# A residual regrouped inside SBUF by 32x32 block transposition, with a smaller first group and another engine issuing the packed loads

### Which function is being tuned?

```python
# x: (2, 4096, 4096) f32; mask: one bit for each 32x32 block of weight
w_masked = weight * block_mask            # 4096 x 4096
x = layernorm(x + x @ w_masked.T)
w = (unpack4bit(weight_packed) - zero_point) * scale   # 4096 x 4096
x = layernorm(x + x @ w.T + bias)
```

### Which lines change?

The second copy of x in HBM (`xn`) is gone. The host permutes the channels in x, the first weights and the mask, so that partition p holds the channel chunks of index 4 * (p % 32) + p // 32. After the casts of x, four instructions on VectorE transpose 32x32 blocks of 32-bit words (pairs of bf16 columns) from `xbuf` into `hbuf`; each eviction adds the PSUM tile to what lies there, in place. The first group has three v instead of four, and all its masks are loaded ahead of x. The two weight loads of a v are split by chunks c instead of by blocks, so that the first 16 matmuls can start after one of them. Mask and packed buffers are three instead of two. ScalarE issues the packed loads, each right after the cast that frees its buffer.

```diff
-    NV0 = 4
+    NV0 = 3
...
-    t_xn = nc.dram_tensor("xn", [C, 2, 128, HW], F32, kind="ExternalInput")
...
+            for i in range(2 * NV0):
+                load_mask(i)
+            for g in range(NCG):
+                if g == NCG - 2:
+                    load_mask(2 * NV0)
+                    load_mask(2 * NV0 + 1)
                 load_x(g)
-                load_w(g)
-            for v in range(NV0, C):
+                load_w0(g)
+            load_w(NV0, 0)
+            load_w(NV0, 1)
+            for v in range(NV0 + 1, C):
                 load_mask(2 * v)
-                load_w(NCG + 2 * (v - NV0))
                 load_mask(2 * v + 1)
-                load_w(NCG + 2 * (v - NV0) + 1)
-                load_xres(2 * (v - NV0))
-                load_xres(2 * (v - NV0) + 1)
...
             transpose_h(0)
-            load_packed(1, 0)
-            load_packed(1, 1)
             load_rows(0)
             load_rows(1)
             transpose_h(1)
...
+            def regroup_x(h, q):
+                e.wait_ge(s_xc, NCG)
+                o = C * HW // 2 * h + 128 * q
+                pat = [[C * HW, 128], [1, 128], [HW // 2, C]]
+                e.transpose(bass.AP(h_i, o, pat), bass.AP(x_i, o, pat)).then_inc(s_rt, 1)
+
             def evict(i):
                 v, h = vh[i]
                 e.wait_ge(s_g1, i + 1)
-                e.wait_ge(q_xr[i % 4], 16 * (i // 4 + 1))
-                e.tensor_tensor(ht(h, v), ps[bank1(v, h)][:, 0:HW],
-                                f32_at(RB_XR + 2048 * (i % 4), HW), ALU.add).then_inc(s_ev, 1)
+                e.wait_ge(s_rt, 2 * h + 2)
+                e.tensor_tensor(ht(h, v), ps[bank1(v, h)][:, 0:HW], ht(h, v),
+                                ALU.add).then_inc(s_ev, 1)
...
+            regroup_x(0, 0)
+            regroup_x(0, 1)
+            regroup_x(1, 0)
+            reduce_mask(2 * NV0 + 2)
+            regroup_x(1, 1)
+            reduce_mask(2 * NV0 + 3)
...
+                e.wait_ge(s_bm, 2 * v + 2)
                 for j in range(2):
...
-                    for b in range(2):
-                        src = f32_at(RB_WR + 8192 * (w % 3) + 4096 * b, 1024
+                    for b in range(4):
+                        src = f32_at(RB_WR + 8192 * (w % 3) + 2048 * b, 512
                                      ).rearrange("p (c n) -> p c n", n=32)
...
+            def load_packed(i):
+                if i < 3:
+                    e.wait_ge(s_red, 2 * C)
+                else:
+                    e.wait_ge(s_cast, i - 2)
+                e.dma_start(out=i32_at(RB_MR + 8192 * (i % 3), 2048),
...
-                e.copy(slab4(k), i32_at(RB_MR + 8192 * (i % 2), 2048)).then_inc(s_cast, 1)
+                e.copy(slab4(k), i32_at(RB_MR + 8192 * (i % 3), 2048)).then_inc(s_cast, 1)
+                if i + 3 < 8 * NCH:
+                    load_packed(i + 3)
...
                 for c in range(C):
+                    if h == 0 and c % 16 == 0:
+                        e.wait_ge(s_wf, NCG + 2 * (v - NV0) + c // 16 + 1)
                     g1(v, c, h)
```

More of the change, by code:

```diff
@@ L30, in build_program @@
     t_xk = nc.dram_tensor("xk", [NCG, 128, 4 * SC], F32, kind="ExternalInput")
-    t_xn = nc.dram_tensor("xn", [C, 2, 128, HW], F32, kind="ExternalInput")
-    t_w0 = nc.dram_tensor("w0", [NCG, 128, 2048], F32, kind="ExternalInput")
+    t_w0 = nc.dram_tensor("w0", [NCG, 128, 512 * NV0], F32, kind="ExternalInput")
     t_w1 = nc.dram_tensor("w1", [C - NV0, 2, 128, 2048], F32, kind="ExternalInput")
@@ L65, in build_program @@
         hst = hbuf.bitcast(F32)
+        x_i = xbuf.bitcast(I32)
+        h_i = hbuf.bitcast(I32)
         ps = [E(nc.psum_tensor("ps%d" % i, [128, HW], F32)) for i in range(8)]
-        RB_WM, RB_WR, RB_MR, RB_XR = 0, 32768, 57344, 73728
+        RB_WM, RB_WR, RB_MR = 0, 32768, 57344
         def f32_at(byte, n):
@@ L119, in sqb, with junk @@
             return acc[:, 2 * SC + HW * (i % 2): 2 * SC + HW * (i % 2 + 1)]
-        def junk(i):
-            return bf_at(RB_XR + 4096 + 1024 * (i % 4), HW)
-        mbs = f32_at(RB_XR + 2048, HW)
+        def junk(t):
+            return bf_at(8192 + 2048 * t, HW)
+        mbs = tmp(3)
         def idx(v, h):
@@ L142, in build_program @@
         q_x = [sem("q_x%d" % i) for i in range(4)]
-        q_m = [sem("q_mask%d" % i) for i in range(2)]
+        q_m = [sem("q_mask%d" % i) for i in range(3)]
         q_w = [sem("q_w%d" % i) for i in range(3)]
-        q_xr = [sem("q_xres%d" % i) for i in range(4)]
-        q_pk = [sem("q_packed%d" % i) for i in range(2)]
+        q_pk = [sem("q_packed%d" % i) for i in range(3)]
         q_bc = [sem("q_rows%d" % i) for i in range(2)]
@@ L154, in build_program @@
         s_xc = sem("s_x_cast")
+        s_rt = sem("s_x_regrouped")
         s_wf = sem("s_w_masked")
@@ L183, in load_mask @@
             def load_mask(i):
[L184 to L187, removed]
+                if i >= 3:
+                    e.wait_ge(s_red, i - 2)
+                e.dma_start(out=i32_at(RB_MR + 8192 * (i % 3), 2048),
+                            in_=t_mk.ap()[i // 2, i % 2]).then_inc(q_m[i % 3], 16)
             def load_x(g):
@@ L193, in load_x, with load_w0, load_w @@
                             in_=t_xk.ap()[g]).then_inc(q_x[g % 4], 16)
[L195 to L198, removed]
-                e.dma_start(out=f32_at(RB_WR + 8192 * (i % 3), 2048),
[L200 to L218, removed]
+            def load_w0(g):
+                if g >= 3:
+                    e.wait_ge(s_wf, g - 2)
+                e.dma_start(out=f32_at(RB_WR + 8192 * (g % 3), 512 * NV0),
+                            in_=t_w0.ap()[g]).then_inc(q_w[g % 3], 16)
+            def load_w(v, j):
+                i = NCG + 2 * (v - NV0) + j
+                e.wait_ge(s_wf, i - 2)
+                e.dma_start(out=f32_at(RB_WR + 8192 * (i % 3), 2048),
+                            in_=t_w1.ap()[v - NV0, j]).then_inc(q_w[i % 3], 16)
             def load_rows(n):
@@ L239, in _ @@
             e.dma_start(out=shs[:], in_=t_sh.ap()).then_inc(q_sh, 16)
[L240 to L252, removed]
+            for i in range(2 * NV0):
[4 more added lines that the diff above has]
+                    load_mask(2 * NV0 + 1)
                 load_x(g)
-                load_w(g)
-            for v in range(NV0, C):
+                load_w0(g)
+            load_w(NV0, 0)
+            load_w(NV0, 1)
+            for v in range(NV0 + 1, C):
                 load_mask(2 * v)
-                load_w(NCG + 2 * (v - NV0))
                 load_mask(2 * v + 1)
-                load_w(NCG + 2 * (v - NV0) + 1)
-                load_xres(2 * (v - NV0))
-                load_xres(2 * (v - NV0) + 1)
[L262 to L267, removed]
+                load_w(v, 0)
+                load_w(v, 1)
             transpose_h(0)
-            load_packed(1, 0)
-            load_packed(1, 1)
             load_rows(0)
@@ L273, in _ @@
             transpose_h(1)
[L274 to L280, removed]
+            for n in range(2, NCH):
+                load_rows(n)
             for j in range(8):
@@ L311, in reduce_mask @@
             def reduce_mask(i):
-                e.wait_ge(q_m[i % 2], 16 * (i // 2 + 1))
-                src = i32_at(RB_MR + 8192 * (i % 2), 2048).rearrange("p (b n) -> p b n", b=2)
+                e.wait_ge(q_m[i % 3], 16 * (i // 3 + 1))
+                src = i32_at(RB_MR + 8192 * (i % 3), 2048).rearrange("p (b n) -> p b n", b=2)
                 e.tensor_reduce(bmr[:, 2 * i: 2 * i + 2], src, AX.X, ALU.add).then_inc(s_red, 1)
@@ L329, in evict @@
                 e.wait_ge(s_g1, i + 1)
-                e.wait_ge(q_xr[i % 4], 16 * (i // 4 + 1))
-                e.tensor_tensor(ht(h, v), ps[bank1(v, h)][:, 0:HW],
-                                f32_at(RB_XR + 2048 * (i % 4), HW), ALU.add).then_inc(s_ev, 1)
+                e.wait_ge(s_rt, 2 * h + 2)
+                e.tensor_tensor(ht(h, v), ps[bank1(v, h)][:, 0:HW], ht(h, v),
+                                ALU.add).then_inc(s_ev, 1)
             def unpack(n, k):
                 i = 8 * n + k
-                e.wait_ge(q_pk[i % 2], 16 * (i // 2 + 1))
-                t = i32_at(RB_MR + 8192 * (i % 2), 2048)
+                e.wait_ge(q_pk[i % 3], 16 * (i // 3 + 1))
+                t = i32_at(RB_MR + 8192 * (i % 3), 2048)
                 e.tensor_scalar(t, t, shs[:, 0:1], 15, ALU.logical_shift_right,
@@ L369, in epi_a @@
                 e.wait_ge(s_es, 4 * (j // 4) + 4)
-                if i >= 4:
+                if i < 4:
+                    e.wait_ge(s_cen, 2 * C)
+                else:
                     e.wait_ge(s_x2, i - 3)
+                    e.wait_ge(s_q2, i - 3)
                 e.scalar_tensor_tensor(tmp(t), bcrow(n, 1), esum[:, j: j + 1],
@@ L414, in _ @@
             e.memset(epsc[:], 1e-5).then_inc(s_cst, 1)
[L415 to L418, removed]
+            for i in range(2 * NV0):
                 reduce_mask(i)
[L420 to L423, removed]
```

(134 more changed lines are left out.)

### Where does the old version spend its time?

One profiled execution on the slowest core, in us unless ns is written; L12 is line 12 of the kernel. 1 busy time (PEld: TensorE's weight loads), 2 busy tenths in 40 slices (PEclk: granted clock), 3 DMA queues, 4 the chain that ended last, 5 costly groups with the idle time before them and its releaser, 6 DMA issues.

```text
span 1079.0 us, 12500 instructions; the slowest of 8 cores (1070.5 to 1079.0 us)
## 1 busy us (share of the span) xinstructions
PE 913.7 (85%) x4132; PEld 407.6 (38%) x4132; DVE 512.4 (47%) x691; ACT 424.1 (39%) x549; POOL 155.3 (14%) x133
## 2 busy tenths in 40 slices
PE   0088899999999999967399927599999999999893
PEld 0033344444444444422144413244444444444341
DVE  4422444444444444443387205466464646464654
ACT  0164434433344443333421504653434242524375
POOL 0000133333333333334230000000000000000000
PEclk9999999999999999987799968799999999999897
DMA  8999999999999999998555754154535454454277
GB/s 275 322 347 337 338 334 342 331 343 338 334 339 340 338 339 335 340 332 269 194 149 101 196 145 176 73 214 158 207 135 199 142 185 157 161 181 156 79 312 312
DMA packets 76495, 267.15 MB, mean 248 GB/s; under 512 B 39568, under 2 KB 39568, under 8 KB 48784
## 3 DMA queue, kind: packets, MB, share of 16 engines
q1 hardware_dynamic: 76432, 266.37, 72.8%
HBM read 241.17 MB, written 16.78 MB: 239 GB/s over the span
## 4 chain that ended last, share of the span: by engine, by line
DMA 43%; PE 26%; DVE 9%; SPq 8%; ACT 7%; issue 5%; DVEq 0%; ACTq 0%
DMA ring<-mk 34%; PE ps L660 26%; SPq L237 7%; DVE bmr L314 7%; DMA ring<-pk 6%; DMA ring<-w 2%; DMA ring<-xn 2%; ACT ring L507 2%; ACT ring L538 1%; ACT xbuf L552 1%; ACT ring L624 1%; ACT ring L560 1%; DVE ring L338 1%; DVE hbuf L351 0%; DVE xbuf L387 0%
## 5 line engine op out<-in xcount | busy, mean ns | idle before, releaser
L630 PE MATMUL ps<-xbuf,ring 128*128 128x512 bf16 x2048 | 457.0, 386 | 84.6 <-ACT ring L507 60.7
L660 PE MATMUL ps<-ring,hbuf 128*128 128x512 bf16 x2048 | 451.3, 383 | 44.5 <-ACT ring L538 32.6
L630 PEld LDWEIGHTS ps<-xbuf,ring 128*128 128x128 bf16 x2048 | 201.7, 99 | 339.9 <-issue 110.9
L660 PEld LDWEIGHTS ps<-ring,hbuf 128*128 128x128 bf16 x2048 | 201.5, 99 | 293.9 <-issue 58.2
L314 DVE TENSOR_REDUCE bmr<-ring 128x2 f32<-128x2048 int32 x64 | 146.3, 2286 | 191.9 <-DMA ring<-mk 191.7
L538 ACT CAST ring<-ring 128x2048 bf16<-128x2048 int32 x64 | 120.4, 1896 | 197.3 <-DVE ring L338 144.3
L338 DVE TENSOR_SCALAR ring<-ring,shs 128x2048 int32<-128x2048 int32 x64 | 81.6, 1283 | 202.4 <-DMA ring<-pk 202.4
L521 ACT ACTIVATE ring<-ring,bm 128x1024 bf16<-128x1024 f32 x112 | 122.1, 1138 | 93.5 <-DMA ring<-w 78.9
L303 POOL TENSOR_TENSOR acc<-acc,hbuf 128x512 f32<-128x512 f32 x64 | 74.0, 1156 | 403.7 <-DVE hbuf L331 403.7
L529 ACT ACTIVATE acc<-hbuf 128x512 f32<-128x512 bf16 x64 | 39.8, 623 | 168.1 <-DVE hbuf L331 167.0
L307 POOL TENSOR_TENSOR acc<-acc 128x512 f32<-128x512 f32 x64 | 81.1, 1267 | 7.5 <-ACT acc L529 7.3
(11 more groups left out here) (32 smaller groups left out, 97.1 us busy)
## 6 DMA issues: line engine op xcount, KB each, us to landing
ring<-mk SPq DMA_DIRECT2D x64, 1024.0 KB, 11.6
ring<-w SPq DMA_DIRECT2D x64, 1024.0 KB, 14.2
ring<-pk SPq DMA_DIRECT2D x64, 1024.0 KB, 5.7
hbuf<-xk SPq DMA_DIRECT2D x8, 2048.0 KB, 21.3
ring<-xn SPq DMA_DIRECT2D x64, 256.0 KB, 14.4
out<-ring SPq DMA_DIRECT2D x16, 1024.0 KB, 4.9
acc<-szb SPq DMA_DIRECT2D x8, 768.0 KB, 4.2
xbuf<-hbuf SPq DMA_TRANSPOSE x64, 2.4
```

What stands on the lines that cost most here:

```text
L630: i = e.matmul(ps[bank1(v, h)][:, 0:HW], wm_w(v, c), xt(h, c), start=(c == 0), stop=(c == C - 1), skip_group_check=True)
L660: i = e.matmul(ps[BANK2[j]][:, 0:HW], hbuf[:, o: o + 128], slab(v), start=(v == 0), stop=(v == C - 1), skip_group_check=True)
```

### What were the times without the change?

| quantity | value |
|---|---|
| time, median of 3 runs | 1087.74 us (1080.79 to 1175.65) |
| profiled execution: time | 1080.96 us |
| profiled execution: span of the slowest core | 1079.0 us (cores 1070.5 to 1079.0) |
| PE busy | 913.7 us, 85% of the span |
| VectorE, ScalarE, GpSimd busy | 512.4, 424.1, 155.3 us |
| bytes moved by DMA | 267.15 MB, mean 248 GB/s |
| mean granted TensorE clock | 0.952 of full speed |

### Faster or slower?

Change in run time: -2.4%.

The changed kernel takes 1055.47 us (median of 5 runs, 1050.85 to 1134.3) against 1084.19 us of the kernel before; the ratio is 0.9755, with a 95% interval from 0.9723 to 0.9787. It is about 2.4% faster, less than half of what was forecast. An execution in which the cores of one die ran at a lower granted clock (the 1134.3 us: 0.87 to 0.89 against 0.95 to 0.96 on the other die) is left out of every ratio. The profiled execution took 1053.45 us, with a span of 1051.9 us on the slowest core (core 3; the others 1033.4 to 1050.6). 250.37 MB were moved instead of 267.15.

The account below looks back on a forecast made before the run. DMA and TensorE shared the limit up to the middle of the kernel; after the change TensorE alone should set the steady stretch. 1081 less 33 (first product) and 26 (second gap) gave 1022 us, range 1004 to 1050.

Parts of the forecast that it names:

- the first product would be bound by TensorE alone: First product's steady stretch: loads per row pair take 12.4 us instead of 14.0, matmuls 13.9, so TensorE alone sets it.
- the four block transpositions would be over in time: VectorE, before the first product needs its banks again: four transpositions of 4,096 words, estimated at 4.6 us each, end.
- the first product would gain 33 us: Second product starts near 518 us instead of 551, with the first group ending near 108 and 8 us left for waits.
- packed loads issued by ScalarE don't wait behind the transposition queue: Second gap, 610 to 650 us: loads avoid SyncE's transpose queue, winning 26 of 32.6 us of waits for casts.
- The strongest way to slower: VectorE's block transpositions take some 30 us each, evictions wait, TensorE stalls about 100 us: 1122 us; slower chance 0.02.

### Why was the prediction wrong, and where it was right?

The changed kernel was forecast at 1022 us (range 1004 to 1050) and took 1055.5 against 1084.2: faster, but by 29 us instead of 59. The slowest core gains 29 us up to the start of the second product and 8 from the second half of its stripe 1 on, and loses 10 in between, where 26 were to be won. By the two profiles the gain falls short of the forecast by some 32 us: 36 in between and 4 up to the second product, less the 8 at the end, which were not forecast.

**That the first product would be bound by TensorE alone: right, and this is where the gain comes from.** Without the second copy of x the steady stretch shows TensorE busy for 135.0 of 135 us (133.7 before); the waits for masked weights and for the sums on GpSimd, 36 us together, are gone, one of 17.4 us with another cause (next step) has come, and the second product starts at 533 instead of 562 us. Little of that is the steady stretch: 33 of the 41 us that TensorE waited behind the first group in the kernel before lie behind 468 us, where the last residual and packed loads came late and the DMA share fell to 0.64. The change took the residual out there and also moved the packed loads and reordered VectorE's shifts and evictions. The issuing engine is not what counts: with the packed loads back on SyncE the second product started at 532.6 us. The residual, the new order and the smaller first group were not tried one by one. With 64 idle loads of 256 KB put back (16.8 MB, the residual's bytes), the second product started at 598 us and the kernel took 1119 us, while its control without them took 1063. That run loads the queue harder than the residual did (317 GB/s in the steady stretch against 338 in the kernel before, which moves as many bytes), so the share of the bytes in the 29 us is not shown.

**That the four block transpositions would be over in time, at 4.6 us each: wrong by size.** They took 8.2 us each. VectorE could not reach the next mask and the first eviction before 139 us, and TensorE, done at 124.5, stood for 17.4 us. With plain copies of 2.3 us in their place that wait vanished, the second product started 18 us earlier and the kernel took 1042.4 us, 13 less. The estimate took the rate of a reduction, 1.1 ns an element, for that of a transposition, which took 2.0 ns a word. The Trainium skill gives a rate for it: "Pipelined to sustain one element per cycle per lane" (Vector Engine (DVE) Microarchitecture Reference, The reshape front-end and per-opcode configuration). If the reduction's 1.1 ns is taken for one cycle, which no run here shows, this case doesn't agree for 4,096 words of 32 bits with strides of 1 KB: it took nearly two. Whether the stride or the width of the word is to blame wasn't tried.

**That the first product would gain 33 us: 29.1, but by two errors that nearly cancel.** The start of the second product was put at 518 us and came at 533. The first group ended near 110.6 instead of 108 us (the start of its last matmuls at 105.4 and 24 of them at 0.217 us), the 17.4 us just told stood where 8 had been left for waits, and the 2.6 us of matmuls for the sums were not in it. The start before was put at 551 us and had been 562: the sum had left out the matmuls for the sums there too, and that groups behind a wait ran slower (32 matmuls in 8.6 to 9.4 us instead of 7.1, in windows whose granted clock reads 0.94 to 0.72).

**That packed loads issued by ScalarE don't wait behind the transposition queue and win 26 us of the gap at 610 us, where TensorE waited for casts of packed weights: this is the step that failed, and the main reason why half of the forecast is missing.** On the slowest core this stretch lost 10 us instead. The loads indeed no longer wait, but the step took the transposition queue's 47 us for fixed. With packed loads in flight on ScalarE's queue the 32 transpositions took 80 us (78 to 94 on the eight cores), landing after 20.3 us instead of 2.4 (median of those issued between 591 and 640 us). The centered sums need the last of them, so the wait for casts that was to go came back as a wait for sums, 30 us instead of 12, and the stretch from the end of stripe 0 to the second half of stripe 1 grew from 70.8 to 81.0 us. Three runs show it. With the loads back on SyncE, and all else of the change kept, the transpositions took 49 to 52 us and the kernel 1036.5 us: this part of the change costs 19 us by the medians, 24 by the ratios to the kernel before. With the loads of stripe 1 held until the transpositions had landed they took 43 to 44 us and the kernel 1038.9, in a single run. With an eighth of the bytes in those loads the kernel took 1016.9 us; that this is near the forecast is luck, since the other seven eighths are not loaded at all there. That the work of the other engines on SBUF slows the transpositions is ruled out by the small loads: with all other work left in place the transpositions took 47 to 63 us, the longer ones where full loads of the next stripe came in at the end.

The Trainium skill has the rule that was missed: DMAs issued by different engines run on the same 16 DMA engines and interleave, so issuing them from several saves only issue time (DMA: Bandwidth & Descriptors, Issuing engines are not separate DMA queues). The trace agrees that they are not independent: 412 packets per us of SyncE's queue with the transpositions alone, 109 beside ScalarE's loads. The trace of the kernel before had a hint: there a transposition takes 1.2 us to issue, but one that was issued shortly behind two packed loads and two loads of the rows of scale, zero point and bias, on the same queue, took 5.6 us.

**The rest.** From the second half of stripe 1 on the same 1,664 matmuls take 362.7 us instead of 369.3, which was not foreseen: the kernel before waited for casts in its last stripe twice (3.5 and 1.5 us), the changed one doesn't; that is 5.0 of the 6.6 us. With SyncE as the issuer it is 362.6 too, so the issuing engine is not the reason. The third packed buffer and the new order of shifts and casts are left, and neither was tried alone. The strongest way to slower, transpositions of 30 us each, was the right spot with too large a size.

### What carries over to other kernels?

A load that stands behind a slow queue costs its wait, but it also leaves that queue alone: before moving it to another queue, ask what its bytes will meet on the shared DMA engines and whether that is what the next stage waits for. An operation without a row in the trace deserves a bound at twice its estimate, and what it holds up on its engine (here masks and evictions) belongs in the sum. When a wait is taken away, follow the stage to its next wait: it may end nearly as late.

### What did the runs show of the hardware?

- DMA transpositions yielded to plain loads on another queue by far more than half: 412 packets per us alone (14,009 in 34 us), 109 beside 1 MB loads whose packets are some thirty times as large (7.3 KB against 0.24). The loads slowed too, from 6.0 to 13.7 us.
- A block transposition on VectorE of 128 x 4,096 words of 32 bits with 1 KB strides on both sides took 8.2 us; a plain copy of the same bytes as 8,192 bf16 took 2.29 us.
- The rate of a queue is not set by the size of its loads alone: with 256 KB loads among 1 MB loads the kernel before moved 338 GB/s in the steady stretch, and the run with 64 such loads put back in another order moved 317. Why it differs wasn't found.
